# Moving work between the slots of an attention kernel's schedule, and the first loads between two queues

### What does this kernel compute?

```python
h = einsum('bfr,hr->bfh', x, W) + b                 # tokeniser
h = layernorm(h) * gamma + beta
h = h * 0.5 * (1 + erf(h / sqrt(2)))                # GELU
z = layernorm(h)
Q, K, V = proj(z, Wq, bq), proj(z, Wk, bk), proj(z, Wv, bv)
attn = softmax(Q @ K.T / sqrt(16))                  # (8, 16, 1500, 1500)
h = h + (attn @ V) @ Wo.T + bo
...
```

### What was edited?

In the table, qk 10 leaves the slot of the GELU for unit 3, slots 17 to 23, and the fifth tokeniser piece makes room for it; in unit 4 the statistics and the application of the LayerNorm, one output row and one transpose each come two slots earlier; in unit 5 the flag moves from slot 9 to 15 and two value projections by two slots. In unit 3 the softmax sums are applied in slot 18, not 14. The exponentials of even slots no longer wait for the product with V of six slots before. Before the first unit, SyncE loads chunk 1 after the stores of chunks 2 and 3, and ScalarE's queue loads all of chunks 3 and 5.

```diff
-    STATS = {(4, 5): 0, (5, 2): 1, (5, 18): 2}
-    APPLY = {(4, 8): 0, (5, 5): 1, (5, 22): 2}
+    STATS = {(4, 3): 0, (5, 2): 1, (5, 18): 2}
+    APPLY = {(4, 6): 0, (5, 5): 1, (5, 22): 2}
...
-    place(3, "tok", (9, 4), (15, 5))
-    gather_in(4, 2, "qk", 10, 11)
-    place(4, "out", (7, 8), (15, 9), (19, 10))
-    place(4, "turn", (11, 0), (13, 1))
+    place(3, "tok", (9, 4), (13, 5))
+    place(3, "qk", (17, 10))
+    gather_in(4, 2, "qk", 11)
+    place(4, "out", (5, 8), (15, 9), (19, 10))
+    place(4, "turn", (9, 0), (13, 1))
     place(5, "norm", (3, 5))
     place(5, "out", (5, 11))
-    place(5, "flag", (9, 1))
     place(5, "turn", (11, 2), (13, 3))
-    place(5, "val", (15, 0), (19, 1))
+    place(5, "flag", (15, 1))
+    place(5, "val", (17, 0), (21, 1))
...
-    TAKE, INVERT, NORMALISE = 1, 9, 14
+    TAKE, INVERT = 1, 9
+    NORMALISE = [18 if u == 3 else 14 for u in range(NU)]
...
                 for k in range(NC):
                     store_halves(0, 2 * k)
                     store_halves(0, 2 * k + 1)
+                    if k == 1:
+                        lay_out(sp, 0, 1)
                     lay_out(sp, 0, 2 * k)
-                    lay_out(sp, 0, 2 * k + 1, (0, 1) if k < NC - 1 else (0,))
...
-                        if k == NORMALISE and n > 0:
+                        if k == NORMALISE[u] and n > 0:
                             store_attended(n - 1)
-                        if k == NORMALISE + 1:
+                        if k == NORMALISE[u] + 1:
                             while stored:
                                 lay_out(sp, *stored.pop(0))
...
-                lay_out(act, 0, 2 * NC - 1, (1,))
+                for k in range(1, NC):
+                    lay_out(act, 0, 2 * k + 1)
...
                             act.wait_ge(s_sc, at(s_sc, w + 1))
-                            if w >= 6 and w % 2 == 0:
-                                act.wait_ge(s_pv, at(s_pv, w // 2 - 2))
...
-                    if k == NORMALISE and n > 0:
+                    if k == NORMALISE[u] and n > 0:
                         normalise(n - 1)
```

### What does the profiler show before the change?

The page is one execution under the profiler, slowest core; times in us unless marked ns, Lnnn a source line. Parts: engine busy times, 40 slices in busy tenths (PEclk is TensorE's granted clock), DMA queues, the critical chain, the costliest instruction groups (busy, mean ns, idle before and its releaser), DMA issues.

```text
span 2286.0 us, 123455 instructions
## 1 busy us (share of the span) xinstructions
PE 2074.4 (91%) x56576; PEld 868.6 (38%) x56576; DVE 971.2 (42%) x2291; ACT 2128.7 (93%) x2346; POOL 390.6 (17%) x637
## 2 busy tenths in 40 slices
PE   4798999899998999989999899989999899998885
PEld 2432444344433344334443344434443344433223
DVE  5344334452445434453345533445244542433115
ACT  2499999999999999999999999999999999998994
POOL 2212102130112201131011310213011220111003
PEclk7899999999999999999999999999999999999998
DMA  2312121222111211221121212122211121122001
GB/s 72 82 38 54 40 61 36 59 53 51 47 50 49 64 44 42 57 66 44 49 56 37 71 41 61 37 59 53 51 48 49 50 54 47 41 60 53 19 10 37
DMA packets 115906, 113.92 MB, mean 50 GB/s; under 512 B 41667, under 2 KB 111862, under 8 KB 115377
## 3 DMA queue, kind: packets, MB, share of 16 engines
q1 hardware_dynamic: 112520, 103.85, 17.9%
q10 hardware_dynamic: 2856, 2.08, 0.4%
HBM read 55.16 MB, written 36.86 MB: 40 GB/s over the span
## 4 chain that ended last, share of the span: by engine, by line
ACT 65%; PE 16%; issue 8%; DVE 3%; SPq 3%; POOL 2%; DMA 1%; DVEq 1%; POOLq 0%; ACTq 0%
ACT prob L592 65%; PE PS L1077 6%; PE PS L1047 4%; PE PS L969 2%; SPq L304 2%; PE PS L999 1%; DMA thin<-Osb 1%; SPq L340 1%; PE PS L949 1%; POOL Hs L450 1%; PE PS L1024 1%; PE PS L984 1%; DVE HL L691 0%; DVE HL L689 0%; DVE z L667 0%
## 5 line engine op out<-in xcount | busy, mean ns | idle before, releaser
L592 ACT ACTIVATE prob<-PS 125x1000 f32<-125x1000 f32 x2304 | 2076.6, 1090 | 72.3 <-PE PS L1047 70.3
L1077 PE MATMUL PS<-prob,Vst 64*17 64x500 f32 (+1 forms) x18432 | 1192.0, 580 | 0.7 <-DVE Hs L758 0.6
L1047 PE MATMUL PS<-QA,KA 64*32 64x500 f16 (+1 forms) x18432 | 935.7, 378 | 121.0 <-ACT prob L592 108.8
L1047 PEld LDWEIGHTS PS<-QA,KA 64*32 64x32 f16 (+1 forms) x18432 | 265.1, 90 | 1084.9 <-ACT prob L592 1054.8
L1077 PEld LDWEIGHTS PS<-prob,Vst 64*17 64x17 f32 (+1 forms) x18432 | 334.6, 93 | 33.8 <-issue 7.5
L458 POOL TENSOR_TENSOR sq<-HL 128x500 bf16<-128x500 f16 x96 | 97.9, 1020 | 960.7 <-DVE HL L691 960.7
L689 DVE TENSOR_SCALAR HL<-PS,b_qk 128x500 f16<-128x500 f32 x90 | 66.5, 739 | 445.7 <-PE PS L969 445.7
L969 PE MATMUL PS<-zT,w_qk 64*32 64x250 f32 x5760 | 236.4, 384 | 20.5 <-DVE HL L691 14.5
L465 POOL TENSOR_TENSOR Y<-Hs,be_ln 125x256 f32<-125x256 f32 x96 | 70.2, 731 | 467.0 <-DVE Hs L758 467.0
L999 PE MATMUL PS<-w_o,oT 64*32 64x128 f32 (+1 forms) x6144 | 125.5, 272 | 17.8 <-DMA oT<-Osb 8.2
L969 PEld LDWEIGHTS PS<-zT,w_qk 64*32 64x32 f32 x5760 | 100.0, 107 | 97.7 <-PE PS L969 32.9
(11 more groups left out here) (88 smaller groups left out, 943.3 us busy)
## 6 DMA issues: line engine op xcount, KB each, us to landing
qk_halves_scratch<-HL SPq DMA_DIRECT2D x96, 250.0 KB, 2.3
QA<-qk_halves_scratch SPq DMA_DIRECT2D x384, 62.5 KB
KA<-qk_halves_scratch SPq DMA_DIRECT2D x380, 62.5 KB
oT<-Osb SPq DMA_DIRECT2D x384, 31.2 KB, 2.3
out<-Y SPq DMA_DIRECT2D x23, 448.0 KB
X<-in_x SPq DMA_DIRECT2D x16, 234.4 KB
thin<-Osb SPq DMA_DIRECT2D x96, 7.8 KB
Den<-thin SPq DMA_DIRECT2D x96, 7.8 KB
```

Source lines behind the costliest of these rows:

```text
L592: act.activation(prob[0:T, 2 * (w % 6):2 * (w % 6) + 2, :], PS[0:T, 2 * (w % 2):2 * (w % 2) + 2, 0:QC], ACT.Exp, scale=scl)\
L1047: last = pe.matmul(PS[lo:hi, bank, 0:QC], KA[rows, G % NG, h // 2, t * T + lo:t * T + hi], QA[rows, G % NG, h // 2, c * QC:(c + 1) * QC], ...
L1077: last = pe.matmul(PS[lo:lo + HD + 1, bank + r, 0:QC], Vst[rows, b % 2, t, g * HG + j, :], prob[rows, (HG * t + j) % 12, :], start=(t == 0 ...
```

### How fast was the old version?

| what | before |
| --- | --- |
| median of 3 runs (lowest to highest) | 2288.55 us (2286.79 to 2288.61) |
| profiled execution, its own time | 2287.75 us |
| span of its profile | 2286.0 us |
| ACT (ScalarE) busy | 2128.7 us, 93% |
| PE (TensorE matmul) busy | 2074.4 us, 91% |
| DVE (VectorE) busy | 971.2 us, 42% |
| POOL (GpSimd) busy | 390.6 us, 17% |
| exponentials L592, 2304 of them | 2076.6 us busy |
| granted TensorE clock, mean | 0.981 |

### Did it help?

Faster: a run takes 1.1% less time than it did.

The changed kernel takes 2263.14 us (median of 4 runs, 2260.5 to 2265.54) against 2288.58 us before (median of 4, 2286.79 to 2291.0): a ratio of 0.9888 with a 95% interval of 0.9871 to 0.9905, so 25.4 us or 1.1% faster. The profiled execution took 2263.96 us, with a span of 2261.9 us. The forecast of 2245 us missed, and the time lies 1 us outside its range.

A forecast was written before the change was run, and what follows sets the result against it. ScalarE was taken to bound the kernel from first to last exponential. Gains of 20 + 6 + 13 + 5 = 44 us, against 1 us of new waits, gave 2245 us, range 2236 to 2262.

The forecast's parts named there:

- the forecast of 44 us: Whole kernel: gains of 20 at the GELU, 6 in the last batch, 13 in units 4 and 5, 5 at the start.
- That ScalarE bounds the kernel and that only its idle times can be won: First to last exponential, 0.90 us apart: gains only from 70.3 us of waits for scores and from work before 87 us.
- 20 us at the GELU: Slot after the GELU: with one projection there, it ends under the GELU; all seven waits, 20 us together, go.
- 6 us in the last batch: Last batch, both projections without a GELU: of 8.7 us waiting, one projection half covered remains; 6 us won.
- 5 us at the start: Before unit 0: stores of chunks 4 and 5 behind 24 loads, not 32; first exponential at 82, not 87.2 us.
- The wait taken from the exponentials: Even slots' exponentials: they start equally far apart in even and odd slots, so removing this wait gains nothing.
- 13 us from moving transposes, rows and the flag apart in units 4 and 5: Waits of 1.0 us in unit 4 and about 1.7 us in unit 5, six batches: of 16 us, 13 go.
- 1 us for new waits elsewhere: Unit 3, nearly full in odd slots, and its later softmax sums, stored before the next unit's: 1 us lost.

### Why was the prediction right in direction and wrong in size?

The measured outcome, 2288.6 to 2263.1 us, has one main cause: a projection of queries taken out of the slot in which ScalarE computes the GELU. Put alone into the kernel before, with the tokeniser piece and the later sums that make room for it, it gives 2263.9 us, a ratio of 0.9881 where the whole change has 0.9888. With the projection alone put back into that slot (the tokeniser piece and the later sums kept), the changed kernel takes 2295.1 us; the waits there are then 27.2 us, 20.3 before the change, and these 7 us come from the later sums. In the traces the exponentials' waits for scores behind the GELU fall from 20.3 to 2.0 us over seven batches, and in the same slot of the last batch from 8.7 to 3.0.

Step by step, for the forecast of 44 us:

- That ScalarE bounds the kernel and that only its idle times can be won held: the exponentials are 0.898 us apart before and after, and 24.7 us less of late start and waiting stand beside 25.4 us of time.
- 20 us at the GELU and 6 us in the last batch: right, 18.4 and 5.7 us by the traces.
- 5 us at the start, from two stores that stand behind fewer loads: the stores left 5.6 us earlier, and the first exponential started 4.9 us earlier in the pair of profiles (87.23 and 82.36 us). Over all profiles it is less sure: 87.2 and 85.6 us with the old start, and 81.8 to 84.4 and once 86.0 us with the new one. About 3 us is the fairer size, no run isolated it, and that 5 came out in this pair is partly luck.
- The wait taken from the exponentials, counted as nothing: right. Put back, the kernel took 2257.6 us, no more than 2263.1.
- 13 us from moving transposes, rows and the flag apart in units 4 and 5: wrong. This is the first step that failed. The traces give 14.3 us of such waits before, where the forecast had read 16, and 13.0 after; with these moves undone the kernel took 2266.0 us, 3 us more by the medians and no more than the scatter. Three things stood in place of the 13. Where the flag's piece had held up a transpose (slot 13 of unit 5), 4.3 us did go. Two slots on, the wait is a chain over three engines, which no move touched: a transpose waits for VectorE to copy the one before it, VectorE finishes an output row first, and that row waits for GpSimd, which is 3 us in other additions (4.4 us before and 5.2 after). And 5.0 of the 13.0 us left follow pauses of TensorE for which the profile names no cause; none did before.
- 1 us for new waits elsewhere: wrong, the second step that failed. Outside units 4, 5 and the start the waits rose from 4.8 to 11.2 us, in units that the forecast did not look at. They follow pauses of TensorE for which the profile names no engine and no transfer: 7 of over 0.5 us before, 22 after. 4.4 us of ScalarE's waits in the whole kernel lay within 2.2 us behind such a pause before and 15.8 us after. The kernel with the projection alone has 5.8 us of them. So the rest of the change took 9 us off the other waits (23.6 to 14.6) and brought 10 us of these, which goes far to explain why the whole is no faster than the projection alone.

What these pauses are was tested from two sides. With hardly any traffic in the large transfers, 15 stayed. With half as many matmul instructions for the value and output projections, over as many columns (the values are then not the reference's), one stayed, the waits outside units 4 and 5 and the start fell to a single one of 0.6 us, and the kernel took 2250.8 us. So they come with TensorE's stream of instructions. Where they stand says more: counted along that stream, 20 of the 22 lie at the same place in a block of 256 instructions (remainder 193 to 195 of the count divided by 256), 6 of 7 before the change and none with half the instructions. So they keep step with the blocks of 256 in which the instructions arrive; that this place is the border between two blocks is the likely reading (the count leaves out what the trace doesn't hold, so the remainder itself doesn't tell). Only few blocks show a pause, 20 of some 430, and in dense stretches for the most part: in the 4.4 us ahead of the 22 pauses TensorE ran 61 matmuls and weight loads a us, against 50 over the span. The pause at 422 us lies between two transfers of instructions that are 3.6 us apart, but the one ahead of it had ended before the pause began, so what is missing in that 1 us stays open.

The Trainium skill, in "Runtime: NRT & Kernel Launch", section "Instruction fetch mechanics", says that an engine's instructions stream in by DMA in blocks of 256 (16 KiB), the next fetched while one is executed, and that the cost of crossing a block is "mostly hidden". The traces agree on the blocks: 446 packets carry 7.31 MB, and with 5760 fewer matmuls and 5760 fewer weight loads there are 401, so 11520 / 45 = 256 instructions each. They agree that most blocks come without a pause of over 0.5 us. If the pauses are crossings, the cost is not hidden in the dense stretches: a pause of 0.98 us in the weight loads gave a wait of 0.84 us on the busiest engine, and its waits behind all 22 pauses sum to 15.8 us.

Why the change raised their number from 7 to 22 stays open in the main. With the projection back in the GELU's slot there were 13, with the moves in units 4 and 5 undone 14, with the projection alone 10: no single part makes them, and each count is from one execution (19 in a kernel that differs from the changed one only by a wait on ScalarE). That a TensorE with less idle time has less time to draw instructions ahead would fit; it was not tested.

### What carries over to other kernels?

Where the busiest engine has a stretch in which it does something else, such as an activation table switch, count what the others have to do in it against its length: here one projection of 3 to 4 us hides almost whole under the 5.4 us of GELU and table loads, two with VectorE's turn between them do not, and that was nearly the whole gain. Before two pieces are moved apart to remove a wait, follow it back over all engines to the end of the chain; if it ends in a fixed order on a third engine, the wait stays. When a sum of small waits is forecast to vanish, look for pauses without a releaser in the profile as well, and count the engine's instructions up to each: where the counts agree modulo 256, the pauses come with the stream of instructions, and fewer, wider instructions took them away here.

### What did the runs show of the hardware?

In the changed kernel TensorE stopped 22 times for 0.5 to 1.3 us, mostly in the middle of a product, with no releaser in the profile, and 20 of these stops stood at the same place of a block of 256 of its instructions; halving the instruction count of two kinds of projection at the same number of columns left one stop, at another place, and cutting SyncE's traffic from 103 to 43 MB left 15. ScalarE's exponential of 125x1000 elements shows a duration of 1107 ns but starts every 898 ns, with one semaphore wait ahead of it or two (235 in a row took 211.21 and 211.24 us).
